# A selective scan loop in which 4 of 32 states per chunk get their drive from GpSimd alone and their decay in PSUM, in another order of makers and pieces

## What was changed

A fourth maker, `q` ("lone"), has 4 of the 32 steps of a chunk. For it SP loads the row of B over all partitions too (`b_all`, two buffers), right behind the row of C of the step three earlier; POOL multiplies it by dtu into SBUF (`lone_drive`); and ACT writes the decay of that step into the pair of PSUM banks that holds the drive otherwise, at its step n+2. DVE scans with the two operands' places swapped. PE has nothing but the sum in such a step. So that B can be loaded, ACT copies 112 instead of 96 rows and stores 48 instead of 16 rows of 4 KB in device memory. The makers of all other steps are dealt anew: in a chunk 13 dve, 11 act and 8 pool become 11 dve, 13 act, 4 pool and 4 lone, and nearly all pieces change their steps. The constants around the zeroed and the one row follow from `ONE_AT`.

```diff
-    SPLIT, LOW_AT, ONE_AT = 64, 64, 96
+    SPLIT, LOW_AT, ONE_AT = 64, 64, 112
+    LONES = 2
...
+        b_all = sb("b_all", [P, LONES, CHUNK])
+        lone_drive = sb("lone_drive", [P, LONES, CHUNK])
...
-        TAKE_Y = 4
-        ACT_LATER = {"u": 2, "z": 2, "mixed": 2, "v": 3, "bT": 4, "turn": 2}
+        TAKE_Y = 5
+        ACT_LATER = {"u": 2, "z": 3, "mixed": 2, "v": 3, "bT": 1, "turn": 2}
...
-        MAKERS = ('dddpapadaapadaad', 'pdddpdapdpdpadaa')
-        BY = {"d": "dve", "a": "act", "p": "pool"}
+        MAKERS = ('dddqqadpadaaadad', 'qdaaqaddaapppdaa')
+        BY = {"d": "dve", "a": "act", "p": "pool", "q": "lone"}
...
-        SKIPS = (2, 14)
+        SKIPS = (11, 14)
...
-        V_AT, BACK_AT, OUT_AT, TURN_AT = ((26, 0), (21, 4), (5, 5), (31, 6))
-        U_AT = ((8, 8, 9, 10), (11, 11, 11, 12), (15, 15, 16, 17), (17, 19, 19, 20))
-        Z_AT, MIXED_AT, BT_AT = ((8, 12, 18, 19), (23, 24), 29)
+        V_AT, BACK_AT, OUT_AT, TURN_AT = ((26, 0), (23, 7), (9, 13), (31, 6))
+        U_AT = ((2, 2, 4, 5), (9, 10, 10, 12), (14, 15, 16, 17), (17, 20, 21, 22))
+        Z_AT, MIXED_AT, BT_AT = ((15, 18, 19, 22), (25, 25), 30)
...
-                sp.dma_start(c_all[:, n % RING, :], c_dram[g % 2, s:s + 1, :].broadcast_to([P, CHUNK])
+                sp.dma_start(c_all[:, n % RING, :], cb_dram[g % 2, s:s + 1, :].broadcast_to([P, CHUNK])
                              ).then_inc(c_loaded[n % RING], 16)
+                ahead = n + EARLY
+                if ahead < STEPS and maker(ahead) == "lone":
+                    g, k, s = place(ahead)
+                    lone = made(ahead, "lone")
+                    sp.wait_ge(c_stored, 16 * (g + 1))
+                    if lone >= LONES:
+                        sp.wait_ge(lone_driven, lone - LONES + 1)
+                    sp.dma_start(b_all[:, lone % LONES, :],
+                                 cb_dram[g % 2, B_AT - C_AT + s:B_AT - C_AT + s + 1, :].broadcast_to([P, CHUNK])
+                                 ).then_inc(b_loaded[lone % LONES], 16)
...
+            def drive_alone(n):
+                g, k, s = place(n)
+                lone = made(n, "lone")
+                pool.wait_ge(dtu_ready, KB * g + k + 1)
+                pool.wait_ge(b_loaded[lone % LONES], 16 * (lone // LONES + 1))
+                if lone >= LONES:
+                    pool.wait_ge(scanned, LONE_AT[lone - LONES] + 1)
+                pool.tensor_tensor(lone_drive[:, lone % LONES, :], dtu[:, k, :], b_all[:, lone % LONES, :],
+                                   ALU.mult).then_inc(lone_driven, 1)
...
+                if n + EARLY < STEPS and maker(n + EARLY) == "lone":
+                    drive_alone(n + EARLY)
...
-                    act.copy(low_c[0:B_AT, span], bank[0:B_AT]).then_inc(low_ready, 1)
+                    act.copy(low_c[0:B_AT + NS, span], bank[0:B_AT + NS]).then_inc(low_ready, 1)
...
-                        act.dma_start(c_dram[g % 2], c_rows).then_inc(c_stored, 16)
+                        act.dma_start(cb_dram[g % 2], cb_rows).then_inc(c_stored, 16)
...
-                if n >= EAGER:
+                if n >= 2 and maker(n - 2) == "lone":
+                    was, was_k, was_s = place(n - 2)
+                    act.wait_ge(scanned, n - 3)
+                    act.activation(flat(pair(n)), dt[:, was_k, :], ACT.Exp,
+                                   scale=decay_rate[:, was_k, was_s:was_s + 1]).then_inc(lone_decayed, 1)
+                if n >= EAGER and maker(n) != "lone":
...
-                dve.wait_ge(decay_ready, n + 1)
-                if maker(n) == "dve":
+                if maker(n) == "lone":
+                    dve.wait_ge(lone_driven, made(n + 1, "lone"))
+                    dve.wait_ge(lone_decayed, made(n + 1, "lone"))
+                else:
+                    dve.wait_ge(decay_ready, made(n + 1, "dve", "act", "pool"))
+                if maker(n) == "lone":
+                    pass
+                elif maker(n) == "dve":
...
-                dve.tensor_tensor_scan(state[:, n % RING, :], decay[:, n % RING, :],
-                                       pair(n).rearrange("p a t -> p (a t)"),
+                alone = maker(n) == "lone"
+                dve.tensor_tensor_scan(state[:, n % RING, :],
+                                       flat(pair(n)) if alone else decay[:, n % RING, :],
+                                       lone_drive[:, made(n, "lone") % LONES, :] if alone else flat(pair(n)),
...
-                    if n < EAGER:
+                    if n < EAGER or maker(n) == "lone":
```

## What the kernel has to compute

```python
# x (2, 2048, 128), layer-normed; 256 channels, 16 states of each
xz = x @ W_in
x_m, z = jnp.split(xz, 2, axis=-1)
x_m = silu(conv(x_m) + conv_b)                  # called u in the kernel
dt_low, Bc, Cc = jnp.split(x_m @ W_x, [64, 80], axis=-1)
dt = softplus(dt_low @ W_dt + b_dt)
A = -jnp.exp(A_log)
dA = jnp.exp(dt[..., None] * A[None, None])     # the decay
dB = dt[..., None] * Bc[:, :, None, :]
def step(state, inp):
    da_t, db_t, u_t = inp
    s = da_t * state + db_t * u_t               # db_t * u_t is the drive
    return (s, s)
y = jnp.einsum('blms,bls->blm', states, Cc)     # sum over the 16 states
y = (y + x_m * D) * silu(z)
out = y @ W_out
```

## The kernel as it stood

| | |
|---|---|
| median of 3 runs | 860.6 us (856.63 to 863.07) |
| the profiled execution | 862.87 us, its span 861.1 us |
| instructions | 11546 |
| busy in the span: PE, DVE, ACT, POOL | 647.0, 582.6, 488.2, 568.6 us |
| DMA | 95.59 MB, 111 GB/s on average |
| granted TensorE clock | 0.85 of full speed on average |

### Its profile

The page is one execution under the profiler, slowest core; times in us unless marked ns, Lnnn a source line. Parts: engine busy times, 40 slices in busy tenths (PEclk is TensorE's granted clock), DMA queues, the critical chain, the costliest instruction groups (busy, mean ns, idle before and its releaser), DMA issues. The chain is left out here.

```text
span 861.1 us, 11546 instructions
## 1 busy us (share of the span) xinstructions
PE 647.0 (75%) x3819; PEld 488.6 (57%) x3819; DVE 582.6 (68%) x1084; ACT 488.2 (57%) x925; POOL 568.6 (66%) x394
## 2 busy tenths in 40 slices
PE   6679997899978999789777665789461971389932
PEld 4237774786657866678566543656251860266631
DVE  6368899888999889998997578722114578843310
ACT  2259779776897768987772485533211369113301
POOL 6019899888998889988997300578862020178775
PEclk8967999899998999889999675599885895569967
DMA  5034555444453455554542524433335004053332
GB/s 149 0 101 149 172 177 173 165 133 175 179 174 127 152 177 161 160 162 152 191 171 99 144 84 104 111 68 42 41 28 110 1 2 104 4 151 41 41 40 24
DMA packets 68698, 95.59 MB, mean 111 GB/s; under 512 B 15290, under 2 KB 48867, under 8 KB 68643
## 3 DMA queue, kind: packets, MB, share of 16 engines
q1 hardware_dynamic: 56818, 85.19, 31.7%
q0 software_dynamic: 11264, 8.66, 7.8%
q10 hardware_dynamic: 560, 1.05, 0.4%
HBM read 81.73 MB, written 13.11 MB: 110 GB/s over the span
## 5 line engine op out<-in xcount | busy, mean ns | idle before, releaser
L361 POOL TENSOR_TENSOR product<-state,c_all 128x1024 f32<-128x1024 f32 x128 | 301.0, 2376 | 33.2 <-issue 17.1
L462 ACT ACTIVATE decay<-dt,decay_rate 128x1024 f32<-128x1024 f32 x128 | 143.7, 1141 | 21.4 <-DVE state L616 19.7
L616 DVE TENSOR_TENSOR_SCAN state<-decay,m_psum 128x1024 f32<-128x1024 f32 x64 | 144.6, 2279 | 10.5 <-ACT decay L462 4.2
L616 DVE TENSOR_TENSOR_SCAN state<-decay,carry,m_psum 128x1024 f32<-128x1024 f32 x64 | 147.7, 2337 | 5.8 <-ACT decay L462 1.7
L780 PE MATMUL m_psum<-ident,product 128*128 128x128 f32 x1024 | 143.1, 287 | 5.4 <-POOL product L361 5.4
L1211 POOL DMA_INDIRECT f_got<-f_table,f_tokens x64 | 65.4, 1022 | 110.2 <-DVE f_tokens L1396 94.1
L780 PEld LDWEIGHTS m_psum<-ident,product 128*128 128x128 f32 x1024 | 123.0, 149 | 20.1 <-issue 10.2
L1270 ACT ACTIVATE f_f_T<-f_psum,f_b_T 128x512 f32<-128x512 f32 x64 | 44.0, 687 | 150.5 <-PE f_psum L1548 150.5
L440 ACT ACTIVATE drive_T<-dtu_T,b_T 128x128 f32<-128x128 f32 x352 | 110.9, 391 | 9.3 <-PE m_psum L804 8.6
L804 PE MATMUL m_psum<-ident,drive_T 128*128 128x128 f32 x608 | 89.8, 296 | 21.1 <-DVE state L616 20.3
L804 PEld LDWEIGHTS m_psum<-ident,drive_T 128*128 128x128 f32 x608 | 76.7, 154 | 41.0 <-DVE state L616 28.9
(11 more groups left out here) (207 smaller groups left out, 973.0 us busy)
## 6 DMA issues: line engine op xcount, KB each, us to landing
c_all<-c_dram SPq DMA_DIRECT2D x128, 512.0 KB, 4.1
f_table<-f_rows SPq DMA_DIRECT2D x2, 2176.0 KB, 9.4
X<-in_L_attn_a_x SPq DMA_DIRECT2D x4, 512.0 KB, 7.5
f_w_raw<-in_L_ffn_fc2s SPq DMA_DIRECT2D x1, 2048.0 KB, 16.9
between<-f_f SPq DMA_DIRECT2D x1, 2048.0 KB, 9.4
X<-between SPq DMA_DIRECT2D x4, 512.0 KB, 6.0
out<-f_f SPq DMA_DIRECT2D x1, 2048.0 KB, 10.5
carry<-state SPq DMA_DIRECT2D x64, 0.5 KB, 2.4
```

Of the source, the lines that this page charges most:

```text
L361: pool.tensor_tensor(product[:, n % RING, :], state[:, n % RING, :], c_all[:, n % RING, :], ALU.mult).then_inc(product_ready, 1)
L462: act.activation(decay[:, n % RING, :], dt[:, k, :], ACT.Exp, scale=decay_rate[:, k, s:s + 1]).then_inc(decay_ready, 1)
L616: dve.tensor_tensor_scan(state[:, n % RING, :], decay[:, n % RING, :], pair(n).rearrange("p a t -> p (a t)"), 0.0 if starts_batch(g) else ...
```

## Measured

New time over old: 0.9879, so faster.

| | before | after |
|---|---|---|
| median (lowest to highest), four runs each | 861.84 us (856.63 to 863.86) | 848.05 us (843.48 to 850.85) |
| ratio, after to before, 95% interval | | 0.9879 (0.9836 to 0.9923) |
| profiled execution, its span | 862.87, 861.1 us | 845.47, 843.7 us |
| first scan's start to last scan's end | 57.91 to 466.66: **408.75 us** | 57.19 to 448.71: **391.52 us** |
| the rest of the profiled execution | 454.12 us | 453.95 us |

What follows compares the result with a forecast made beforehand. DVE with its stalls was taken to set the scan loop's pace, POOL following. Terms -9.7 - 7.9 - 5.5 - 6.0 + 8.3 + 0.7 + 1.2 + 4.0 gave -14.9 us, so 847 us, range 838 to 864.

Steps and rivals of the forecast that it cites:

- out: Last projection's matmuls, now at steps 9 and 13, leave the step of z's gating; DVE's wait before X<-X goes: -7.9 us.
- u: At most two units of u per PE step instead of three in step 11; two thirds of 8.3 us waits go: -5.5.
- (b): DVE idle 1.77 us before a force behind six PE matmuls, three times (5.3 us), plus nine small gaps (3.0 us).
- bT: b_T matmuls move from step 29 to 30, behind step 30's transposes, which then don't wait for dt: -6.0 us.
- (d): DVE idle 1.73 us at the chunk's end; 7.5 us for three such places and the small gaps right behind them.
- silu and gating: ACT's silu moves to step 25, DVE's gating to 24; 3.6 us lost in each of three chunks: +8.3, last chunk +0.7.
- mixed: ACT's copies of step 27 end near T+24.2, DVE wants the second at T+23.8: +1.2 us over three chunks.
- POOL reaches PE's queue: POOL at 97% of the loop lags; PE's sum of a product stands ahead of transposes: one us a chunk, +4.0.
- POOL takes over: Rival: POOL's work grows and 20 of its 33.2 us idle time stay: 857 us; chance 0.20.
- ACT is late at the lone exponentials: Rival: each of 16 lone scans waits 1.3 us for ACT's exponential, other stalls double: 878 us, half 863; chance 0.15.
- All new waits are hidden: Rival: only POOL's 382.6 us and 3 us around it remain of the loop: 840 us; chance 0.12.
- The port blocks: Rival: lone scans, whose drive is in SBUF, wait half a product of POOL, 16 x 1.2 = +19: 866 us; chance 0.02.

Runs made afterwards that it cites:

- half_lone: Changed kernel with POOL multiplying only the first half of each lone drive, the rest left out of the computation: 844.99 us, ratio 0.9862, loop 388.88 us.
- out_bT_later: Kernel before with last projection's second half moved from step 5 to 6, dtu's turn 6 to 7, b_T 29 to 30: 873.35 us, ratio 1.0180.
- makers_only: Changed kernel with piece tables, takes and skips of the kernel before, so only makers and lone steps are new: 884.43 us, ratio 1.0272, loop 421.75 us.
- a_at_7: Changed kernel with the drive of step 7 in each chunk made by ACT instead of POOL: 843.89 us, ratio 0.9842, loop 388.39 us.
- u_at_4: Changed kernel with the first tile of u in PE's steps 4, 4, 5, 5 instead of 2, 2, 4, 5: 846.59 us, ratio 0.9889.
- after_again: The changed kernel run once more, unaltered, for the spread: 848.38 us, ratio 0.9893, loop 391.72 us.

## Afterwards

### Why the prediction was right, and where it was not

The forecast took the loop to 393.6 us; it is 391.5. By its own steps, against the profiled executions:

| step | forecast | measured | read from |
|---|---|---|---|
| 8 forces fewer | -9.7 | -9.8 | group of forces, 63.1 for 52 before (one of them outside) and 53.3 for 44 |
| a lone scan costs what a scan costs | 0 | 0 | 2271 and 2329 ns beside 2276 and 2338 |
| "out": X<-X | -7.9 | -7.9 | its idle time, 7.9 to 0.0 |
| "u": the waits of (b) | -5.5 | -8.3 | all gone: three forces, 5.3, and nine gaps before scans, 3.0 |
| "bT": the waits of (d) | -6.0 | -7.1 | all gone: steps 30 and 31 of three chunks |
| silu and gating | +9.0 | +2.3 | 2.5 to 4.8 |
| mixed | +1.2 | +0.3 | b_split 0.7 to 1.0 |
| POOL reaches PE's queue | +4.0 | +3.1 | the six waits of the last chunk that go in half_lone |
| stall at step 5 | none | +9.1 | 3.21, 2.98, 2.87 |
| DVE's dt waits for the softplus | none | +1.2 | 0 to 1.2 |
| all else: small waits that came and went, busy time | none | -0.1 | what is left |
| sum | -14.9 | -17.2 | the loop: 408.75 to 391.52 |

**What held.** The terms of the forces and of "out", to a tenth of a microsecond; lone scans and lone drives (2.41 forecast at 2.39); POOL busy 379.0 us, forecast 382.6, and idle 12.6, forecast 11; that the loads of B's rows stay off the path. ACT's exponential into PSUM takes 1.112 us, in the forecast's bounds of 1.01 and 1.14.

**What failed.** *The step "where a stall goes" was mis-sized.* It has the gating 3.6 us late in each of three chunks by adding up ACT's lists from the end of scan 18 (T) on; the trace has 1.64, 1.54 and 1.67. ACT's timeline in the first chunk, where T is 115.23, shows why, in the first rows of step 21's list:

```profile
112.81 1.14 ACT L492 ACTIVATE decay<-dt,decay_rate 128x1024 f32<-128x1024 f32 x1
113.85 1.05 ACT L487 COPY y_T<-m_psum 128x512 f32<-128x512 f32 x2
```

The list starts at T-2.4, nearly as forecast (T-2.25), but the decay's 1.14 us overlap the next row by 0.1: neighbouring rows of ACT run into each other, and over the list to the first silu of z, some fifteen such rows, that makes about 1.5 us by which the sum of the durations is too long. The lone exponential was done at T+2.3 (T+2.9 forecast), steps 23 to 25 at T+11.5 (T+12.9), the first silu of z at T+15.9 (T+17.4). DVE for its part, with small waits for PE, wanted z at T+14.4 (T+13.8). So ACT comes in time for the lone exponential, and none of the 16 is waited for. *The step on "u" looked at one end only.* It asked whether PE has at most two units in a step, not what the bank under them waits for: DVE's dt in step 3. That PE would stand there was to be had from the order alone, as dt of step 3 is what frees the bank of step 2's units; how long, only from the rows. Its count is off as well: step 17 too has two units, and eight of the steps that take units are d or q, not five. And two thirds of (b) was a guess; all of it went. *The POOL term* was right in kind and nearly in size, but not one us a chunk: 3.1 us in the last chunk and next to nothing in the other three. Two of its six waits (1.1 us) are traced along the way that it named, a sum that waits for its product ahead of what DVE needs; for the other four that way is likely, not shown. So the sum leaves out 10.3 us (9.1 at step 5, 1.2 before dt) and is 12.4 us too dark elsewhere (silu 6.7, (b) 2.8, (d) 1.1, mixed 0.9, POOL 0.9). That these nearly cancel is why 847 is so near 848; the sum owes that to luck.

**The method's limit.** The terms were made for the whole change and don't hold for its parts. Makers alone gave +13.0 and not -9.7, pieces alone +32.9; and out_bT_later, which takes away the same waits as "out" and "bT" by other moves, +8.8 and not -13.9. A term names a wait that goes; whether another takes its place depends on all other tables.

**The rivals.** *POOL takes over*: no. Its idle time fell from 33.2 to 12.6 us where that rival wanted 20 left, and taking 18.6 us from it gives 2.6, all in the last chunk. *ACT is late at the lone exponentials*: not here, and it is no fancy: 10.3 us in makers_only, and 3.4 in a_at_7, with ten more microseconds on ACT. *All new waits are hidden*: no, 28 us of DVE's idle time are left. *The port blocks*: not with the decay in PSUM; with it in SBUF, 24.6 us on lone scans and 20.2 on products, and the loop 25.6 us longer, more than the 19 that the rival had worked out.

**What stays open.** DVE still waits some 28 us in the loop, and of two edits that removed 5.9 and 3.8 us of it one got back 1.2 and the other nothing. The traces name the new waits: forces behind the moved units, a scan of step 11 (0.70 and, from 0.27, 1.13 us), b_split for ACT's copies. Whether an order of the pieces exists in which they don't come back, no run shows. Nor does any run isolate the 16 more loads and the 48 stored rows, or the four waits of the last chunk whose way from POOL isn't traced.

### What to carry to other kernels

In a loop whose engines work off fixed lists of a step each, ask of every piece that you move two things: what stands behind it in its queue, and what frees the bank under it, and in which step of the other engine; the one stall that this prediction missed, and the 18 us of out_bT_later, are both of the second kind. Take single terms as forecasts for the whole change only: its two halves, each by itself, made the kernel 2.7 and 3.8% slower. A path that hands work to GpSimd beside a busy DVE kept its gain here only with one operand of DVE's instruction in PSUM (with both in SBUF the loop was 25.6 us longer), and its worth may lie in a third engine that it relieves, as with PE in the lone steps. And look for an engine's load chunk by chunk: POOL, 97% busy all along, cost DVE time in the one chunk that has no pieces of the next beside it.

### What the runs showed of the hardware

**PE comes back slow from these waits, and that may eat part of a stall's removal.** In the table of stretches of the kernel after, PE's granted clock (PEclk) around the stall of the second chunk, and then the same places in u_at_4:

```profile
160.00:166.50 6.50, 0.90 (x8) 0.66 (x7) 6.41 (x5) 5.66 (x13) 6.50 (x4) 0.77 0.44 171
166.50:170.40 3.90, 3.88 (x6) 1.71 (x7) 3.90 (x2) 3.90 (x7) 3.90 (x3) 0.51 0.44 142
170.40:175.00 4.60, 4.60 (x36) 3.83 (x34) 1.62 (x2) 0.11 (x1) 4.60 (x3) 1.00 0.33 115
```

```profile
165.30:169.50 4.20, 4.13 (x17) 3.67 (x18) 4.20 (x3) 4.20 (x10) 4.20 (x3) 0.50 0.36 116
```

```profile
165.37 3.65 PE L823 MATMUL m_psum<-ident,product 128*128 128x128 f32 x16 [4.55 <-DVE state L658]
168.82 2.31 PE L727 MATMUL m_psum<-xn_T,w_tap 128*128 128x512 f32 x4
```

After PE had stood 5.62 us, its clock was 0.51 of full speed, the 1.2 GHz level of the two (1.2 and 2.4), and four matmuls of line 727 took 3.78 us that take 1.88 at full clock (at 172.71 in u_at_4). The gap is there in u_at_4 too, as the lone steps give PE nothing to do until POOL and DVE have come that far: 4.55 us, then a clock of 0.50 and sixteen matmuls of sums in 3.65 us (2.03 in the kernel after, at nearly full clock), 1.6 us more. So u's units came off the wait for dt, but PE started at half speed in either kernel; this is the likely reason why 3 us of stall shrank to 1.2 and not to 0. The Trainium skill (TensorE: Matmul & The Clock Gate, HAM oscillation) tells of pauses, there for DMA, after which each burst of matmuls starts cold; the rows agree, here for a wait for DVE (0.51 and 0.50).

**The clock also moves the time outside the loop.** after_again is the same program as after, and its first scan starts at 61.97 us instead of 57.19. A row of its timeline of PE in the start-up:

```profile
24.96 5.37 PE L727 MATMUL m_psum<-xn_T,w_tap 128*128 128x512 f32 x8 [2.21 <-ACT u L419]
```

The same eight matmuls take 3.67 us in the kernel after, where the granted clock from 24 to 32 us is 1.00; here it is 0.79. The first scan comes 4.8 us later, and outside its loop the whole execution takes 459.4 us, 5.5 more than the kernel after's 454.0. Four of the runs of after lie at 843.5, 845.5, 850.6 and 850.9 us, and this is a likely, though not a proven, reason for the two groups.

**Writing PSUM is a little cheaper for ACT.** The same exponential takes 1112 ns into PSUM (16 times) and 1142 into SBUF (110 times).
